# Two float16 parts instead of three bfloat16 parts in a graph kernel's propagations, and written-out gathers

## What was changed

The features are split into two float16 parts, the second scaled by 4096, so a matmul streams 96 columns. In place of one reduction over three parts, VectorE scales the low part and adds the high one. In the third layer's loop the parts are made from `pn` directly, the accumulation into `x3` goes behind the signal to TensorE. The second layer's 126 groups of gathers are written out instead of looped, and read their row numbers from `idx_msg` itself; ScalarE's copies remain only in passes that this data doesn't enter.

```diff
+XPART = 2 * D
+LOW = 4096.0
-        XP = [scr[:, k * 1800:(k + 1) * 1800].bitcast(BF16).rearrange("p (q j f) -> p q j f", j=3, f=D) for k in range(2)]
+        XP = [scr[:, k * 1800:k * 1800 + NT * D].bitcast(F16).rearrange("p (q j f) -> p q j f", j=2, f=D) for k in range(2)]
...
-            def gather(k, g):
-                pool.wait_ge(s_idx, g + (k + 1))
-                pool.wait_ge(s_seg, g + (k + 1))
-                pool.sem_inc(s_mark, 1)
+            def gather(k, lists):
                 for t in range(4):
                     pool.indirect_dma_start(out=GM[:, k % 3, t * D:(t + 1) * D], out_offset=None, in_=msg_table,
-                                            in_offset=bass.IndirectOffsetOnAxis(ap=IDX[:, k % 3, t:t + 1], axis=0)).then_inc(s_gath[k % 3], 16)
-
-            for k in range(6):
-                gather(k, 0)
+                                            in_offset=bass.IndirectOffsetOnAxis(ap=lists[:, t:t + 1], axis=0)).then_inc(s_gath[k % 3], 16)
+
+            for g in range(UG):
+                pool.wait_ge(s_seg, g + 1)
+                gather(g, idx_msg[:, ST + 4 * g:ST + 4 * g + 4])
...
-            with pool.Fori(0, most1 // WT + 1) as p:
-                with pool.Fori(pool.snap(first, min_val=0, max_val=1), BODY) as i:
-                    g = pool.snap(p * UG + i * 6)
-                    for k in range(6):
-                        gather(k, g)
...
-                                    last = nc.tensor.matmul(psum[:, m, 0:PART], lhsT=adj_blk[:, q, m, :], rhs=parts[:, q, :, :],
+                                    last = nc.tensor.matmul(psum[:, m, 0:XPART], lhsT=adj_blk[:, q, m, :], rhs=parts[:, q, :, :],
...
-                    if not (last and k > 3):
+                    if lists and not (last and k > 3):
                         stage1((k + 2) % 6, c + (ST + 4 * (k + 2)), g + (k + 2))
...
-            for k in range(2):
-                stage1(k, ST + 4 * k, k)
...
+            def sum_of(y, b, c):
+                high, low = bank_of(b)
+                c.do(vec.tensor_scalar(y, low, 1.0 / LOW, None, ALU.mult))
+                return vec.tensor_tensor(y, y, high, ALU.add)
 
             def split(parts, z, r, m0, m1):
 
                 X = parts[:, m0:m1, :, :]
                 V.do(vec.tensor_copy(X[:, :, 0, :], z))
                 V.do(vec.tensor_tensor(r, z, X[:, :, 0, :], ALU.subtract))
-                V.do(vec.tensor_copy(X[:, :, 1, :], r))
-                V.do(vec.tensor_tensor(X[:, :, 2, :], r, X[:, :, 1, :], ALU.subtract))
+                V.do(vec.tensor_scalar(X[:, :, 1, :], r, LOW, None, ALU.mult))
...
+            V.did(vec.tensor_scalar(st(8), dinv_in[:, :], LOW, None, ALU.mult))
...
-                        vec.tensor_reduce(y, bank_of(b), AX.X, ALU.add).then_inc(s_bank, 1)
+                        sum_of(y, b, L).then_inc(s_bank, 1)
                         dve.wait_ge(s_bank, i * (2 * NB) + ((2 + u) * NB + b + 1))
                         L.do(vec.tensor_tensor(y, y, bc(st(0)[:, m0:m1]), ALU.mult))
                         L.do(vec.scalar_tensor_tensor(pn, pn, rec[:, bass.ds(n + K, 1)], y, ALU.mult, ALU.add))
+                        X = XP[1 - u][:, m0:m1, :, :]
+                        L.did(vec.tensor_tensor(X[:, :, 0, :], pn, bc(dinv_in[:, m0:m1]), ALU.mult))
+                        L.do(vec.tensor_tensor(r, pn, bc(st(8)[:, m0:m1]), ALU.mult))
+                        L.do(vec.scalar_tensor_tensor(X[:, :, 1, :], X[:, :, 0, :], -LOW, r, ALU.mult, ALU.add))
+                        dve.sem_inc(s_xp, 1)
                         L.did(vec.scalar_tensor_tensor(x3[:, m0:m1, :], pn, small[:, bass.ds(n + 49, 1)], x3[:, m0:m1, :], ALU.mult, ALU.add))
-                        L.do(vec.tensor_tensor(y, pn, bc(dinv_in[:, m0:m1]), ALU.mult))
-                        X = XP[1 - u][:, m0:m1, :, :]
-                        L.do(vec.tensor_copy(X[:, :, 0, :], y))
-                        L.do(vec.tensor_tensor(r, y, X[:, :, 0, :], ALU.subtract))
-                        L.do(vec.tensor_copy(X[:, :, 1, :], r))
-                        L.do(vec.tensor_tensor(X[:, :, 2, :], r, X[:, :, 1, :], ALU.subtract))
-                        dve.sem_inc(s_xp, 1)
```

More of the change, by code:

```diff
@@ L658, in _ @@
             most = pool.value_load(passes[0:1, 1:2], min_val=0, max_val=BLANK)
-            first = pool.alloc_register("pool_first")
-            pool.reg_mov(first, 1)
-            with pool.Fori(0, most1 // WT + 1) as p:
-                with pool.Fori(pool.snap(first, min_val=0, max_val=1), BODY) as i:
-                    g = pool.snap(p * UG + i * 6)
-                    for k in range(6):
-                        gather(k, g)
-                pool.reg_mov(first, 0)
+            with pool.If(most1 > WT - 1):
+                with pool.Fori(0, most1 // WT) as p:
+                    with pool.Fori(0, BODY) as i:
+                        g = pool.snap(p * UG + i * 6)
+                        for k in range(6):
+                            pool.wait_ge(s_idx, g + (k + 1))
+                            pool.wait_ge(s_seg, g + (UG + k + 1))
+                            pool.sem_inc(s_mark, 1)
+                            gather(k, IDX[:, k % 3, :])
             pool.wait_ge(s_node, 16)
@@ L829, in propagate @@
                             for q in range(NT):
-                                last = nc.tensor.matmul(psum[:, 3 + (b - 1) % 5, (m - m0) * PART:(m - m0 + 1) * PART], lhsT=adj_blk[:, q, m, :],
+                                last = nc.tensor.matmul(psum[:, 3 + (b - 1) % 5, (m - m0) * XPART:(m - m0 + 1) * XPART], lhsT=adj_blk[:, q, m, :],
                                                         rhs=parts[:, q, :, :], start=(q == 0), stop=(q == NT - 1))
@@ L1184, in pick, with body1 @@
                 last.then_inc(s_gtmp, 1)
-            def body1(i, b, last=False, extra=None):
+            def body1(i, b, last=False, extra=None, lists=False):
                 at = (lambda v: v) if isinstance(b, int) else act.snap
@@ L1223, in _ @@
                     with act.Fori(0, BODY - 1) as i:
-                        body1(i, act.snap(p * BODY + i + BODY))
-                    body1(BODY - 1, act.snap(p * BODY + (2 * BODY - 1)), last=True)
+                        body1(i, act.snap(p * BODY + i + BODY), lists=True)
+                    body1(BODY - 1, act.snap(p * BODY + (2 * BODY - 1)), last=True, lists=True)
             act.wait_ge(s_w, 16 * 7)
@@ L1549, in bank_of @@
                 if b == 0:
-                    return psum[:, 0:TPB, 0:PART].rearrange("p m (c f) -> p m f c", c=3)
-                return psum[:, 3 + (b - 1) % 5, 0:(BANKS[b][1] - BANKS[b][0]) * PART].rearrange("p (m c f) -> p m f c", c=3, f=D)
+                    return psum[:, 0:TPB, 0:D], psum[:, 0:TPB, D:XPART]
+                both = psum[:, 3 + (b - 1) % 5, 0:(BANKS[b][1] - BANKS[b][0]) * XPART].rearrange("p (m c f) -> p m c f", c=2, f=D)
+                return both[:, :, 0, :], both[:, :, 1, :]
+            def sum_of(y, b, c):
+                high, low = bank_of(b)
+                c.do(vec.tensor_scalar(y, low, 1.0 / LOW, None, ALU.mult))
+                return vec.tensor_tensor(y, y, high, ALU.add)
             def split(parts, z, r, m0, m1):
@@ L1580, in _ @@
                     dve.wait_ge(s_prop, n * NB + b + 1)
-                    vec.tensor_reduce(y, bank_of(b), AX.X, ALU.add).then_inc(s_bank, 1)
+                    sum_of(y, b, V).then_inc(s_bank, 1)
                     dve.wait_ge(s_bank, n * NB + b + 1)
@@ L1840, in _ @@
             L = Count(dve, v_l2)
-            PER = 2 * (1 + 8 * NB)
+            PER = 2 * (1 + 7 * NB)
             with dve.Fori(0, K // 2) as i:
@@ L1855, in _ @@
                         L.do(vec.scalar_tensor_tensor(pn, pn, rec[:, bass.ds(n + K, 1)], y, ALU.mult, ALU.add))
-                        L.did(vec.scalar_tensor_tensor(x3[:, m0:m1, :], pn, small[:, bass.ds(n + 49, 1)], x3[:, m0:m1, :], ALU.mult, ALU.add))
-                        L.do(vec.tensor_tensor(y, pn, bc(dinv_in[:, m0:m1]), ALU.mult))
-                        X = XP[1 - u][:, m0:m1, :, :]
-                        L.do(vec.tensor_copy(X[:, :, 0, :], y))
-                        L.do(vec.tensor_tensor(r, y, X[:, :, 0, :], ALU.subtract))
-                        L.do(vec.tensor_copy(X[:, :, 1, :], r))
-                        L.do(vec.tensor_tensor(X[:, :, 2, :], r, X[:, :, 1, :], ALU.subtract))
-                        dve.sem_inc(s_xp, 1)
+                        X = XP[1 - u][:, m0:m1, :, :]
[3 more added lines that the diff above has]
+                        dve.sem_inc(s_xp, 1)
+                        L.did(vec.scalar_tensor_tensor(x3[:, m0:m1, :], pn, small[:, bass.ds(n + 49, 1)], x3[:, m0:m1, :], ALU.mult, ALU.add))
                 assert L.n == PER
+            dve.wait_ge(v_l2, K // 2 * PER)
             layernorm(H3, LNT3)
```

## The program it belongs to

```python
edge_index = jnp.stack([src, dst])
h = relu(layernorm(x)); x = x + L0(src, dst, h)        # 2 x: x = segment_sum(w * x[c], r)
h = relu(layernorm(x)); x = x + L1(h, edge_weight1, weight1, weight2, bias1, bias2, src, dst, edge_type_8)
#   msg = h2[src, rel_type] * norm; agg = segment_sum(msg, dst)
h = relu(layernorm(x)); x = x + L2(h, edge_index, lap_coefs, mf_weights)
#   prop(h) = segment_sum(enorm * h[src], dst); outs[n] = cn * outs[n-2] + an * prop(outs[n-1]), n to 10
h = relu(layernorm(x)); x = x + L3(h, edge_index, edge_attr_16, W1, b1, W2, b2, W3, b3)
#   a three-layer perceptron per edge on [x[src], x[dst], edge_feat], mean over dst
```

## Baseline

| | |
|---|---|
| median of 3 runs | 2762.18 us (2761.55 to 2763.73) |
| profiled execution: time, span | 2756.14 us, 2753.9 us |
| TensorE clock granted, mean | 0.906 |
| TensorE busy | 2269.0 us (82%), 18953 matmuls |
| VectorE busy | 1883.9 us (68%), 6605 instructions |
| ScalarE busy | 1014.4 us (37%), 2847 instructions |
| GpSimd busy | 1539.3 us (56%), 1633 instructions |

### Profiler output for the unedited kernel

How to read it: one execution, slowest core, us unless ns; L and a number is a source line. 1 busy time by engine, 2 the same in 40 slices (tenths; PEclk the granted TensorE clock), 3 DMA queues, 4 the chain that set the end, 5 groups by cost and what they waited for, 6 DMA issues and landing times.

```text
span 2753.9 us, 69116 instructions
## 1 busy us (share of the span) xinstructions
PE 2269.0 (82%) x18953; PEld 1563.8 (57%) x18954; DVE 1883.9 (68%) x6605; ACT 1014.4 (37%) x2847; POOL 1539.3 (56%) x1633
## 2 busy tenths in 40 slices
PE   2998899867788677674999998888888888888886
PEld 1444489655666455443999998544444444444443
DVE  7999975458877777777766667655555555555555
ACT  2557760125555444442000000444444444444443
POOL 5027777746666777772000000577777777777774
PEclk9999989868877667776999999799999999999998
DMA  1000000123333333332000000333333333333332
GB/s 40 2 10 1 1 3 3 44 74 80 79 80 82 81 85 85 88 84 49 2 3 3 3 3 7 51 53 53 51 53 53 53 52 52 53 52 53 51 53 35
DMA packets 258665, 121.35 MB, mean 44 GB/s; under 512 B 155416, under 2 KB 257352, under 8 KB 258480
## 3 DMA queue, kind: packets, MB, share of 16 engines
q1 hardware_dynamic: 208064, 86.41, 13.3%
q0 software_dynamic: 50416, 32.47, 9.4%
HBM read 110.68 MB, written 8.05 MB: 43 GB/s over the span
## 4 chain that ended last, share of the span: by engine, by line
POOL 20%; PE 16%; issue 14%; DVE 2%; POOLq 0%; ACT 0%; DMA 0%; DVEq 0%; ACTq 0%
POOL adj L677 20%; PE psum L830 12%; PE psum L825 2%; PE psum L1000 1%; PE psum L1022 0%; PE psum L1032 0%; PE psum L1038 0%; PE psum L1025 0%; POOLq L670 0%; PE psum L1016 0%; DMA adj<-node_table,adj 0%; PE psum L848 0%; DVE scr L1852 0%; ACT scr L1229 0%; DVE adj L1905 0%
## 5 line engine op out<-in xcount | busy, mean ns | idle before, releaser
L677 POOL DMA_INDIRECT adj<-node_table,adj x784 | 742.7, 947 | 716.3 <-issue 701.6
L651 POOL DMA_INDIRECT scr<-msg_table,scr x504 | 478.9, 950 | 219.0 <-issue 150.9
L830 PE MATMUL psum<-scr,adj 128*128 128x144 bf16 x6600 | 414.5, 226 | 0.0
L830 PEld LDWEIGHTS psum<-scr,adj 128*128 128x128 f16 x6600 | 412.9, 98 | 0.0
L923 PE MATMUL psum<-scr 125*128 125x192 f32 x672 | 225.7, 456 | 161.5 <-DVE scr L1678 94.3
L1924 DVE CAST adj<-psum 128x192 bf16<-128x192 f32 x196 | 70.1, 358 | 294.8 <-PE psum L1038 294.8
L633 POOL DMA_INDIRECT rec_table<-rel_b,idx_msg x168 | 166.2, 989 | 181.7 <-DVE idx_msg L1450 128.1
L923 PEld LDWEIGHTS psum<-scr 125*128 125x128 f32 x672 | 139.3, 249 | 212.2 <-issue 205.4
L1285 ACT ACTIVATE adj<-psum,adj 128x512 f32<-128x512 f32 x196 | 134.7, 687 | 252.7 <-PE psum L1032 204.2
L1130 ACT ACTIVATE adj<-psum 128x250 f32 (+1 forms) x392 | 181.2, 486 | 118.0 <-PE psum L775 113.6
L1022 PE MATMUL psum<-adj 64*128 64x512 f32 x392 | 221.3, 645 | 0.8 <-ACT adj L1272 0.8
(11 more groups left out here) (362 smaller groups left out, 3906.4 us busy)
## 6 DMA issues: line engine op xcount, KB each, us to landing
scr<-msg_table SPq DMA_DIRECT2D x336, 93.8 KB
adj<-rel_rows SPq DMA_DIRECT2D x196, 128.0 KB
adj<-node_table,adj POOLq DMA_INDIRECT x784
scr<-src_rows SPq DMA_DIRECT2D x84, 128.0 KB
scr<-msg_table,scr POOLq DMA_INDIRECT x504
adj<-in_edge_attr_dram SPq DMA_DIRECT2D x390, 16.0 KB
msg_table<-scr SPq DMA_DIRECT2D x25, 192.0 KB, 2.0
rec_table<-rel_b,idx_msg POOLq DMA_INDIRECT x168
```

Source lines behind the costliest of these rows:

```text
L651: pool.indirect_dma_start(out=GM[:, k % 3, t * D:(t + 1) * D], out_offset=None, in_=msg_table, in_offset=bass.IndirectOffsetOnAxis(ap=IDX[ ...
L677: pool.indirect_dma_start(out=G3[:, k, t, 0:D], out_offset=None, in_=node_table, in_offset=bass.IndirectOffsetOnAxis(ap=IDX3[:, k, t:t + 1 ...
L830: last = nc.tensor.matmul(psum[:, 3 + (b - 1) % 5, (m - m0) * PART:(m - m0 + 1) * PART], lhsT=adj_blk[:, q, m, :], rhs=parts[:, q, :, :], ...
```

## A guess before measuring

TensorE was taken to bound the propagations, with VectorE close behind, and GpSimd the second layer. Sum: 2762 - 127 (third layer) - 14 (first layer) - 20 (second layer's gathers) = 2601 us; likeliest 2600 us, range 2555 to 2640 us.

## On the chip

Change in run time: -4.5%.

The changed kernel takes 2639.1 us (median of 4 runs, 2631.87 to 2639.86), the kernel before 2762.23 us: ratio 0.9548, 95% interval 0.953 to 0.9565, about 123 us less. The profiled execution took 2631.87 us, its span is 2629.9 us. The forecast was 2600 us, with 2555 to 2640 us as the range.

What follows compares the result with a forecast made beforehand.

Steps and rivals of the forecast that it cites:

- The other two terms: First layer's two propagations, 14 us saved, and second layer's written-out gathers on GpSimd, 20 us saved.
- fewer streamed columns in TensorE's propagations: Propagations: 144 columns, not weight loads, cost 63 ns a product; 96 columns would take 42 ns.
- The third layer: Its ten propagations would each fall from 41.2 to 28.5 us, saving 127 us.
- VectorE would come close but not overtake: Propagations: VectorE would need about 2.9 us a bank, TensorE 3.2 us, so TensorE stays the limit.
- the turn of the loop: Third layer: a larger wait at each turn than at a propagation's end, included in 28.5 us a propagation.
- The first layer: Its two propagations would save some 24 us, of which 14 us were counted because gathers await other things too.
- The gathers' term: Second layer: GpSimd nearly without a gap; writing out its gathers would gain 20 us of about 45 us.
- The rival, straight code of 504 gathers that stalls in fetching: Second layer: doubled 0.32 us gaps would cost 162 us, giving about 2783 us; chance of slower 0.03.

## Afterwards

### Why the prediction was right, and where its terms were off

The kernel became faster by 123 us, 4.5%, where 161 us were forecast; 2639.1 us lies just inside the range that ended at 2640 us. One of three terms carried nearly the whole gain: between the two profiles the third layer gave 120.5 of 124.0 us. The other two terms, 34 us of the forecast, came to 3.6 and 1.0 us; that the range still held, by 0.9 us, is luck.

**The main cause: fewer streamed columns in TensorE's propagations.** The forecast said that TensorE sets the pace there, that the columns and not the weight loads cost the 63 ns of a matmul, and that 96 columns would bring it to 42 ns. The trace shows 23.38 us for 550 matmuls from start to start, 42.5 ns each, against 34.37 us and 62.5 ns before, with a granted clock of 1.00, the 2.4 GHz level, within both blocks. The Trainium skill, page "TensorE: Matmul & The Clock Gate", section "Wait — 56ns, not 53.3ns?", gives the spacing of back-to-back matmuls at full clock as the columns divided by 2.4 GHz plus some 2.5 ns; by that I estimate 62.5 ns for 144 columns and 42.5 ns for 96. Both traces agree. The decisive run kept everything of the change but streamed a third part of ones, so 144 columns again: it took 2765.17 us, and its blocks of 550 matmuls took 34.54 us, exactly as before. With the float16 parts alone, and the gathers as before, the kernel took 2634.14 us, the whole gain.

**The third layer was sized well: 127 us forecast, 120.5 us found.** A propagation fell from 41.1 to 29.0 us; the forecast had 41.2 and 28.5 us. It was right that VectorE would come close but not overtake: a chain of eight operations took 2.8 us (forecast 2.9 us; one operation priced at 369 ns took 308 ns) where a bank of TensorE takes 75 x 42.5 ns = 3.2 us, and VectorE waited 0.37 us per bank for it. Of the 0.5 us a propagation that were missing, 0.3 us come from the matmul's pace: scaled with the columns it was 42 ns, and it measured 42.5 ns. The rest is the turn of the loop, whose allowance was a little small: in one turn TensorE stood 2.79 us with nothing to wait for that the trace shows, and then ran its next 75 matmuls in 4.66 us instead of 3.2 us.

**The first layer was mis-sized: 14 us forecast, 3.6 us found.** The forecast took some 24 us off its two propagations and counted 14 us of them as kept. The propagations did save about 21 us. But VectorE next has to work on the sorted row numbers, which come back from DRAM after GpSimd's 280 scatters, and the kernel has this work ahead of the last five of VectorE's 25 copies of the table that the gathers read. The moments in the trace before (start us, us, engine, line): VectorE's last addition, the last scatter, the first work on the row numbers and the first gather.

```profile
498.68 0.21 DVE L1590 TENSOR_TENSOR x<-x,scr 128x48 f32<-128x48 f32 x1
552.07 0.96 POOL L633 DMA_INDIRECT rec_table<-norm_c,idx_msg  x1 [0.30 <-issue]
559.78 0.22 DVE L1611 TENSOR_SCALAR scr<-rel_b 112x128 f32<-112x128 f32 x1
581.22 1.02 POOL L651 DMA_INDIRECT scr<-msg_table,scr  x1 [13.92 <-DMA msg_table<-scr]
```

And after, with the last of the 25 copies:

```profile
477.24 0.21 DVE L1594 TENSOR_TENSOR x<-x,scr 128x48 f32<-128x48 f32 x1
550.92 0.96 POOL L635 DMA_INDIRECT rec_table<-norm_c,idx_msg  x1 [0.30 <-issue]
556.73 0.23 DVE L1615 TENSOR_SCALAR scr<-rel_b 112x128 f32<-112x128 f32 x1 [17.85 <-DMA idx_msg<-rec_table]
574.87 0.56 DVE L1640 COPY scr<-psum 128x384 f32<-128x384 f32 x1 [3.92 <-PE psum L868]
577.57 1.02 POOL L650 DMA_INDIRECT scr<-msg_table,idx_msg  x1 [13.30 <-DMA msg_table<-scr]
```

The propagations ended 21.4 us earlier, the scatters only 1.1 us (551.9 us in place of 553.0 us). So VectorE waited 17.9 us for the row numbers, a wait that the kernel before doesn't have, and the table's last copies and the first gather waited behind it. The step that failed was counting more than half of the saving as kept without following this other input, which was to be seen in the trace before: its scatters ran until 553 us. Whether more is kept with the five copies ahead of the row numbers was not tried.

**The gathers' term was wrong: 20 us forecast, none found.** The forecast took GpSimd for the limit of the second layer because it was nearly without a gap (107.6 us of issue and 30.2 us of waits for ScalarE's copies in 480 us), and expected 20 of about 45 us of removed waits and turns as gain. It gave no row for the 45 us; over the whole second layer 65.5 us of such waits went away. Both were removed: its issue gaps fell from 150.9 to 139.6 us, the longest from 2.3 to 0.6 us, and the 54.2 us of waits for copies were gone. Yet the stage kept 682.1 of 683.1 us, because in the changed kernel GpSimd waits for TensorE's segments, which free the ring of three buffers (560 to 1290 us):

```profile
POOL scr L650 <- PE psum L907: 66.1, 46, 7.1
```

The step that failed was pricing the wait for the copies without asking what the copies waited for: in the same 480 us of the trace before, ScalarE's copies themselves waited 111.4 us for those segments. With the gathers' part alone the kernel took 2765.01 us beside 2760.29 us before (ratio 0.9998 to 1.0031). In both comparisons the kernel with the written-out gathers is the one some 5 us slower (alone 2765.01 beside 2760.29 us before, and with the float16 parts 2639.1 beside 2634.14 us without them); that this is a cost of theirs is not shown. And when half of the 504 gathers were left out, the stage shrank by only 6.7 us and the time stayed at 2636.0 us: GpSimd, with 1.25 us per gather or 630 us for all, only happens to have almost the same pace as the engines behind it. Which of these sets the pace stays open. From 600 to 900 us after the change VectorE was busy for 237 of 300 us and TensorE for 229 us, so both had gaps; none was lightened by itself.

**The rival, straight code of 504 gathers that stalls in fetching, didn't come about**: issue cost 0.31 us a gap written out in the changed kernel (139.6/457) and 0.32 us in the loop (150.9/465), where the rival had it doubled.

### What to carry to other kernels

An engine with hardly a gap isn't thereby the limit: two engines coupled by a small ring can run at nearly the same pace. Here it was lightening one alone that told (half of the gathers left out, 6.7 of 682 us). A wait that is taken out from a chain of waits moves to the next link; look what the awaited instruction was itself waiting for before counting it as gain. In this stream of matmuls with new weights each time, cutting the moving columns paid nearly in full: a third fewer columns took 20.0 of 62.5 ns. Before counting a stage's saving, look up when its consumer's other inputs are ready.

### What the runs showed of the hardware that had not been expected

The turn of a loop costs TensorE more than its gap. At four of the third layer's turns after the change it stood 2.77 to 3.08 us and then ran at a lower clock; busy us per engine (PE, PEld, VectorE, ScalarE, GpSimd), then the granted clock, the busy share of the DMA engines and their GB/s, in the 4.6 us behind a turn, and in the same matmuls in the middle of the loop:

```profile
1355.20:1359.80 4.60, 4.60 (x75) 4.60 (x76) 0.93 (x5) 0.00 (x0) 0.00 (x0) 0.66 0.01 4
1383.20:1386.40 3.20, 3.20 (x76) 3.05 (x72) 2.80 (x12) 0.00 (x0) 0.00 (x0) 1.00 0.02 5
```

A mean of 0.66 is part 1.2 GHz and part 2.4 GHz; with the gap of 2.79 us and 4.66 in place of 3.2 us a turn costs some 4 us, of a pair's 58 us. The kernel before shows the lower clock too: after 2.31 us of standing at a turn, which its trace puts down to VectorE, the granted clock was 0.73 over the next 6.2 us, and 75 matmuls took 6.31 us instead of 4.72 us.

A written-out sequence of indirect DMAs of GpSimd isn't faster than a loop of 24, beyond the loop's own turns: 0.94 us of work and 0.30 us of issue for each, in both.
